# Joining the drain of the attention loop with the class rows' block in a vision tower kernel

## What was changed

The second block and its barrier are gone; its tiles lie in room that the prologue's weight pairs (`wpair`, `wvp`) have left free, and its semaphores are named `cl[...]`. In each engine's function the pipeline stops at step 31, and the drain's stages follow one by one, written with `at(stage, b)`, with the class rows' steps between them. `org` no longer alternates strictly between the PSUM tiles `big` and `scores`, but follows the list `turned`. `base` goes tile by tile over both halves, each as soon as its `org` tile is split. `sizes` does one tile per step from step 18 on, and the last two tiles in the drain. The bias `bo` is loaded to 32 rows rather than 128, and earlier.

```diff
-def unrolled(eng, stages):
+def unrolled(eng, stages, end=None):
...
+def at(stage, b):
+
+    stage(b, b // 2, b % 2)
...
+            late = wpair[:].rearrange("p a j t k -> p (a j t k)").bitcast(F32)
...
+            turned = [big, big, scores, big, scores, big, scores, big]
+            freed = [0, 1, 0, 2, 3, 4, 5, 6]
...
                     unrolled(sp, [(turn_h, 1), (turn_l, 1), (store, -3), (load, 4), (bias_rows, 0), (quant_out, -1),
-                                  (quant_in, 1), (ffn_in, 0), (store_pair, -4)])
-                    sp.dma_start(bo[:], dram["bo"].partition_broadcast(P)).then_inc(s["bo"], 16)
+                                  (quant_in, 1), (ffn_in, 0), (store_pair, -4)], B)
+                    sp.wait_ge(s["bo3"], 48)
+                    sp.dma_start(bo[:B, :], dram["bo"].partition_broadcast(B)).then_inc(s["bo"], 16)
+                    at(store, B - 3)
...
+                    rows_of("w1", "q1")
+                    at(store_pair, B - 1)
+                    for odd in range(2):
+                        sp.wait_ge(s[f"stored{odd}"], 16 * (B // 2))
+                    rows_of("w3", "q3")
...
+                    at(turn_o, B - 2)
+                    at(turn_p, B - 1)
+                    pe.wait_ge(cl["qrep"], 1)
+                    pe.wait_ge(s["p"], B)
+                    pe.wait_ge(s["cs"], B)
+                    for t in range(2):
+                        pe.transpose(scores[:, t, :], cs[:, 1].rearrange("p b h -> p (b h)")[:, t * P:(t + 1) * P], ident[:])
...
+                    at(mean_x, B - 4)
+                    at(out_bias, B - 2)
+                    at(out_a, B - 2)
+                    at(values_a, B - 1)
+                    at(out_b, B - 2)
+                    at(values_b, B - 1)
...
+                    org(0)
+                    at(turn_o, B - 1)
+                    class_values(0, 10)
+                    at(mean_x, B - 3)
+                    at(out_bias, B - 1)
+                    at(out_a, B - 1)
+                    at(out_b, B - 1)
...
+                    class_values(10, 18)
+                    at(mean_x, B - 2)
+                    class_values(18, B)
+                    org(1)
...
+                    org(5)
+                    pe.wait_ge(cl["xlcTl"], 1)
+                    base(0, 1)
+                    pe.wait_ge(cl["qrs"], 1)
+                    pe.matmul(m8[:B, 64:64 + EXPERTS], qr, w["keys"], start=True, stop=True).then_inc(cl["sr"], 1)
+                    base(1, 2)
+                    org(6)
+                    base(2, 4)
+                    org(7)
+                    base(4, 6)
...
+                    base(7, KT)
...
                     def sizes(b, turn, k):
 
-                        if isinstance(b, int) and b >= B - KT:
-                            for first, name, count in ((0, "org", KT), (KT, "down", KT), (KT + RT, "up", RT)):
-                                if 2 * (b - B + KT) == first:
+                        if b >= KT + 6:
+                            t = b - KT - 6
+                            for first, name, count in ((0, "org", KT), (KT, "down", KT), (KT + RT, "up", 2)):
+                                if t == first:
                                     act.wait_ge(s[name], 16 * count)
-                            for t in range(2 * (b - B + KT), 2 * (b - B + KT) + 2):
-                                after(act, s["size"], t)
-                                act.activation(junk, w["ffn"][:, 2 + t, :], ACT.Abs, accum_out=topcol[:, t:t + 1]).then_inc(s["size"], 1)
+                            size(t)
...
+                    at(residual, B - 1)
+                    at(stats_1, B - 1)
+                    at(mean_out, B - 3)
+                    dve.wait_ge(cl["spread"], 1)
+                    dve.tensor_copy(scale[:], class1[:, 0:4]).then_inc(cl["scale"], 1)
+                    at(low_1, B - 2)
                     org(0)
+                    rest(0)
...
-                    dve.wait_ge(s["base"], 2)
+                    dve.wait_ge(cl["base"], 1)
                     dve.scalar_tensor_tensor(x1c, y[:B, :], scale[:B, 3:4], x1c, ALU.mult, ALU.add)
```

More of the change, by code:

```diff
@@ L107, in pipeline @@
         step(i // unroll, i % unroll, True)
-def unrolled(eng, stages):
+def unrolled(eng, stages, end=None):
     offsets = [offset for _, offset in stages]
-    for i in range(-max(offsets), B - min(offsets)):
+    for i in range(-max(offsets), B - min(offsets) if end is None else end):
         for stage, offset in stages:
@@ L687, in attend_phase, with dead @@
             vnew, means = small[:, 256:256 + P + 2 * HEADS], qkv[:, 2, 0:KT]
+            HB = T // HEADS
+            late = wpair[:].rearrange("p a j t k -> p (a j t k)").bitcast(F32)
+            place = [0]
+            def dead(n, rows=P):
+                place[0] += n
+                return late[:rows, place[0] - n:place[0]]
+            z = dead(2 * KEYS).rearrange("p (t k) -> p t k", t=2)
+            ztmp = dead(2 * KEYS).rearrange("p (t k) -> p t k", t=2)
+            pc = dead(2 * P).rearrange("p (t r) -> p t r", t=2)
@@ new lines, in attend_phase @@
+            spare = wvp[:].rearrange("p a t k -> p (a t k)").bitcast(F32)
+            t32, onesr = spare[:B, 0:D], spare[0:1, D:D + P]
+            sel = free[:EXPERTS, 2560:2560 + RT * P].rearrange("e (j p) -> e j p", j=RT)
+            turn = xT[:].rearrange("p a b -> p (a b)")
+            xlcT, meanT = (turn[:, k * KT * B:(k + 1) * KT * B].rearrange("p (t b) -> p t b", t=KT) for k in range(2))
+            m8, scale = small, carried["scale"]
+            class0 = scores[:, 0:4, :].rearrange("p a b -> p (a b)")
@@ L768, in _ @@
                     sp.wait_ge(s["down"], 16 * KT)
[L769 to L774, removed]
+                    sp.wait_ge(s["up"], 32)
+                    sp.wait_ge(s["up2"], 32)
+                    sp.wait_ge(cl["cls"], 16)
+                    sp.wait_ge(cl["wT"], 16 * (2 * KT + 2))
                 @block.tensor
@@ L904, in _, with org @@
                                   (out_bias, -2), (project_v, 0), (score1, 0), (out_a, -2), (values_a, -1), (out_b, -2),
-                                  (values_b, -1)])
+                                  (values_b, -1)], B)
+                    def org(kt):
+                        if kt == 0:
+                            pe.wait_ge(s["org"], 16 * KT)
+                            pe.wait_ge(s["pT"], B)
+                        elif kt == 2:
+                            pe.wait_ge(cl["aoc"], 2)
+                        after(pe, cl["olow"], freed[kt])
+                        for o in range(KT):
+                            last = pe.transpose(turned[kt][:, o, :], w["raw_org"][:, o, kt * P:(kt + 1) * P], ident[:])
+                        last.then_inc(cl["orgt"], 1)
@@ new lines, in class_values @@
+                    def class_values(first, end):
+                        pflat = pc.rearrange("p t r -> p (t r)")
+                        if first == 0:
+                            pe.wait_ge(cl["pc"], 1)
+                            pe.matmul(acc, vce.rearrange("a e h -> a (e h)"), pcc.rearrange("p t r -> p (t r)"), start=True,
+                                      stop=False, skip_group_check=True)
+                        for b in range(first, end):
+                            last = pe.matmul(acc[:, b * HEADS:(b + 1) * HEADS], vall[:, b, 0:HD, :].rearrange("p e h -> p (e h)"),
+                                             pflat[:, b * HEADS:(b + 1) * HEADS], start=False, stop=(b == B - 1),
+                                             skip_group_check=True)
+                        if end == B:
+                            last.then_inc(cl["oc"], 1)
@@ new lines, in base @@
+                    def base(first, end):
+                        for kt in range(first, end):
+                            pe.wait_ge(cl["olow"], kt + 1)
+                            for half in range(2):
+                                cols = slice(half * 512, half * 512 + 512)
+                                hi, lo = (w["org_pair"](kt, part, half) for part in range(2))
+                                pe.matmul(y[:B, cols], carried["xlcTh"][:, kt, :], hi, start=(kt == 0), stop=False)
+                                pe.matmul(y[:B, cols], carried["xlcTh"][:, kt, :], lo, start=False, stop=False)
+                                last = pe.matmul(y[:B, cols], carried["xlcTl"][:, kt, :], hi, start=False, stop=(kt == KT - 1))
+                        if end == KT:
+                            last.then_inc(cl["base"], 1)
@@ new lines, in _ @@
+                    at(mean_x, B - 4)
[4 more added lines that the diff above has]
+                    at(values_b, B - 1)
+                    pe.wait_ge(cl["z"], 1)
+                    for t in range(2):
+                        pe.transpose(scores[:, 2 + t, :], z[:, t, 0:P], ident[:])
+                        last = pe.transpose(classp[:, t * P:(t + 1) * P], z[:, t, T:T + 1], ident[:])
@@ new lines, in _ @@
```

(160 more changed lines are left out.)

369 lines of the change are left out of this document (113 added, 256 removed).

## The computation

```python
h = _L0_tok_ref(log_dt, Lambda, x, 1024)
h = concatenate([broadcast(cls_tok), h], axis=1)      # row 0 is the class row
h = h + _L0_attn_ref(_layernorm(h), ...)
h = h + _L0_ffn_ref(_layernorm(h), W_org, lora_down, lora_up, lora_keys, Wq)
h = h + _L1_attn_ref(_layernorm(h), eta)
h = h + _L1_ffn_ref(_layernorm(h), w1, b1, w3, b3)
...
# in _L0_attn_ref
attn = softmax(q k^T) / sqrt(128)
out = (attn v) @ Wo_w.T + Wo_b
# in _L0_ffn_ref
base = einsum('bsi,oi->bso', x, W_org)
coeffs = softmax((x.mean(axis=1) @ Wq.T) @ lora_keys.T / sqrt(128))
delta = einsum('be,bser,ero->bso', coeffs, einsum('bsi,eir->bser', x, lora_down), lora_up)
return base + delta
```

## Where the time went without the edit

| | us |
|---|---|
| time, median of 3 runs (1802.02 to 1807.2) | 1802.78 |
| the profiled execution's own time | 1801.74 |
| its span in the profile | 1800.0 |
| TensorE (PE) busy | 1644.6 |
| VectorE (DVE) busy | 1435.2 |
| ScalarE (ACT) busy | 816.2 |
| GpSimd (POOL) busy | 169.4 |

### Its profile

One profiled execution on the slowest core, in us unless ns is written; L12 is line 12 of the kernel. 1 busy time (PEld: TensorE's weight loads), 2 busy tenths in 40 slices (PEclk: granted clock), 3 DMA queues, 4 the chain that ended last, 5 costly groups with the idle time before them and its releaser, 6 DMA issues.

```text
span 1800.0 us, 35661 instructions
## 1 busy us (share of the span) xinstructions
PE 1644.6 (91%) x13867; PEld 1083.6 (60%) x13931; DVE 1435.2 (80%) x3038; ACT 816.2 (45%) x1338; POOL 169.4 (9%) x416
## 2 busy tenths in 40 slices
PE   2488889999999578999999999999999999999987
PEld 1377778888887465555655556555565555655543
DVE  7999779999998553687878878788787887877877
ACT  6699658888888621132332323323233232332321
POOL 1000022222221100000000000000000000000000
PEclk7688979999999668999999999999999999999998
DMA  1163668999998263142342423424234243243411
GB/s 50 35 177 94 141 167 239 247 248 244 250 261 208 100 144 94 41 100 66 77 101 60 109 64 72 103 59 105 71 69 107 59 97 78 65 110 60 89 42 39
DMA packets 349148, 204.23 MB, mean 113 GB/s; under 512 B 299360, under 2 KB 321136, under 8 KB 349040
## 3 DMA queue, kind: packets, MB, share of 16 engines
q1 hardware_dynamic: 348736, 202.64, 46.1%
q10 hardware_dynamic: 304, 0.13, 0.1%
HBM read 59.78 MB, written 71.64 MB: 73 GB/s over the span
## 4 chain that ended last, share of the span: by engine, by line
PE 56%; DVE 3%; DMA 1%; issue 1%; ACT 0%; POOL 0%; DVEq 0%; SPq 0%
PE tw_h L1673 6%; PE tw_y L1663 6%; PE tw_y L1662 6%; PE tw_y L1664 6%; PE tw_h L1741 6%; PE tw_ubank L1650 3%; PE tw_ubank L1651 3%; PE tw_ubank L1652 3%; PE tw_y L1729 3%; PE tw_y L1730 3%; PE tw_y L1731 3%; PE tw_r L1709 1%; PE tw_r L1705 1%; PE tw_gram L1682 1%; PE tw_gram L1684 1%; PE tw_gram L1683 1%
## 5 line engine op out<-in xcount | busy, mean ns | idle before, releaser
L1865 ACT ACTIVATE tw_q<-tw_yb 128x1024 bf16<-128x1024 f32 x32 | 33.8, 1057 | 429.1 <-DVE tw_yb L1562 429.1
L1892 POOL TENSOR_TENSOR tw_s<-tw_v,tw_mhalf 128x1 f32<-128x1 f32 x32 | 48.6, 1519 | 753.4 <-DVE tw_v L1573 753.4
L1673 PE MATMUL tw_h<-w_quant,tw_qT 128*128 128x512 bf16 x481 | 110.7, 383 | 6.2 <-DMA tw_qT<-tw_q 3.5
L1741 PE MATMUL tw_h<-w_quant,tw_q2T 128*128 128x512 bf16 x481 | 110.9, 383 | 3.7 <-DMA tw_q2T<-tw_q 2.1
L1837 ACT ACTIVATE tw_hb<-tw_hb 128x1024 f32<-128x1024 f32 x32 | 33.8, 1057 | 154.3 <-DVE tw_hb L1984 154.3
L265 PE MATMUL tok_out<-w_ffn,tok_g 128*128 128x256 f32 x192 | 66.3, 431 | 36.5 <-DVE w_ffn L413 24.7
L2028 DVE TENSOR_SCALAR tw_sums<-tw_rrs 1x1 f32 (+1 forms) x32 | 4.5, 141 | 116.5 <-PE tw_ubank L1711 116.5
L1662 PE MATMUL tw_y<-w_ffn,tw_xT 128*128 128x512 f16 x256 | 97.3, 380 | 0.0
L1663 PE MATMUL tw_y<-w_ffn,tw_xT 128*128 128x512 f16 x256 | 97.3, 380 | 0.0
L1729 PE MATMUL tw_y<-w_ffn,tw_uTh 128*128 128x512 f16 x256 | 97.2, 380 | 0.0
L1664 PE MATMUL tw_y<-w_ffn,tw_xT 128*128 128x512 f16 x256 | 97.2, 380 | 0.0
(11 more groups left out here) (589 smaller groups left out, 4914.7 us busy)
## 6 DMA issues: line engine op xcount, KB each, us to landing
x_scratch<-tok_st SPq DMA_DIRECT2D x64, 256.0 KB, 4.3
x_scratch<-w_quant SPq DMA_DIRECT2D x32, 512.0 KB, 3.4
xp_scratch<-w_quant SPq DMA_DIRECT2D x32, 512.0 KB, 5.3
tw_x<-x_scratch SPq DMA_DIRECT2D x32, 512.0 KB, 4.6
out<-tw_ob SPq DMA_DIRECT2D x32, 512.0 KB, 5.1
w_quant<-x_scratch SPq DMA_DIRECT2D x19, 512.0 KB, 4.7
w_ffn<-in_L_ffn_w SPq DMA_DIRECT2D x32, 256.0 KB, 3.9
w_ffn<-x_scratch SPq DMA_DIRECT2D x8, 512.0 KB, 5.1
```

The lines of the kernel that those rows point to most:

```text
L1673: last = pe.matmul(h[:, cols], qT[:, kt, :], w["w1"][:, kt, cols], start=(kt == 0), stop=(kt == KT - 1))
L1741: last = pe.matmul(h[:, cols], q2T[:, kt, :], w["w3"][:, kt, cols], start=(kt == 0), stop=(kt == KT - 1))
```

## Forecast, written ahead of the run

No engine was full from 598 to 696 us; TensorE's 65.13 us set the floor. Chain to 645 us plus some 31 us ended near 677, gaining 19 us: 1783 us predicted, between 1774 and 1794.

## Measured

Run time went down by 1.0%.

The changed kernel takes 1784.79 us, median of 5 runs (1781.56 to 1791.6), against 1802.78 us before (5 runs, 1801.08 to 1807.2): ratio 0.9898, 95% interval 0.988 to 0.9917. That is 18.0 us less, where 20 were forecast, and lies in the range of 1774 to 1794 us. The profiled execution took 1781.56 us, the shortest of the five.

The account below looks back on a forecast made before the run.

Parts of the forecast that it names:

- What bounds the stretch: From 598 us to the class block's end at 696: no engine full, TensorE's 65.13 us the floor, at most 33 us gained.
- The sum: Drain and class rows: chain to about 645 us, then some 31 us on TensorE, ending near 677 instead of 696.
- The clock: TensorE's granted clock in drain and class work: end nearer 684 us at 0.50 throughout, nearer 672 at 0.71.
- The product tile by tile: Class rows' output product starts tile by tile, not after all eight weight tiles; VectorE had idled 3.80 us for it.
- The border: Between drain and class block, VectorE idle 5.61 us; one border with its bias load is dropped.
- The sizes: Six of eight size operations left in the drain move into the loop, expected to cost nothing to 2 us there.
- The way to slower: Class steps delay the drain's last residuals, nothing won; sizes lengthen ten loop steps by 0.8 us each: about 1811 us.

## Afterwards

### Why the prediction was right

The main cause of the gain is that the class rows' work runs inside the drain's idle times. With everything of the change kept, but the drain's stages put before the class rows' steps on TensorE, VectorE and ScalarE, the kernel took 1800.91 us instead of 1784.79: 16 of the 18 us are gone (by the ratios to the kernel before, 0.9978 and 0.9898, four fifths). The stage from image 29's residual, the addition that ends its attention, to the first instruction of the last phase took 99.44 us in the trace before, 93.74 us in that serial form and 75.24 us after the change.

- **What bounds the stretch.** The forecast said that no engine is full there, and that TensorE's 65 us of work in 98 us set the floor, so that at most 33 us were to be had. After the change TensorE is busy 66.21 of 79 us, and 34.53 of 38 from 598 to 636 us, where it was 15.27. The last phase began 21.3 us earlier (675.00 us, before 696.31), about two thirds of the 33.
- **The sum, right in part by luck.** It put the chain through the class values and the output product near 645 us; in the profiled execution that product's sum was ready at 641.96 us and the normalized class rows at 645.13. It then counted some 31 us for TensorE's remaining work, to end at 677. That work took 24.8 us, to 669.92, at a granted clock of 0.79; and the last addition and the closing of the block, for which the sum had no term, took 5.1 us, to 675.00. The two errors nearly cancelled.
- **Where the gain lies.** The 24.2 us won in the stage are 18.5 from the overlap, 5.61 from the border between the blocks, 3.67 from a shorter drain (33.14 to 29.47 us; with the sizes alone moved in the kernel before it was already 3.6 us shorter), less 2.72 for the longer closing and 0.87 for a class part that ran no faster in serial form. That split takes the serial form's class order as it is; a better serial order would, as an estimate, move up to 6 us from the overlap to the earlier start of the product.
- **The clock.** The forecast left the end between 672 us and 684 us by TensorE's granted clock, from 0.71 as in the class block before down to 0.50. From 598 to 677 us it was 0.68 on average: 0.56 up to 636 us, with 0.50 from 620 to 640, and 1.00 from 657 to 672. The lines below, of TensorE's timeline after the change, show the product's matmuls at both levels: they follow each other at 0.42 us up to 657 us and at 0.21 after it. The Trainium skill, page "TensorE: Matmul & The Clock Gate", Part 1, states that matmuls of 512 columns follow each other at 215.7 ns at full clock and 426.7 ns at half; the trace agrees, with 0.21 and 0.42 us.

```profile
655.74 0.63 PE L1012 MATMUL at_y<-w_ffn,c_xlcTh 128*32 128x512 f16 x1
656.17 0.63 PE L1013 MATMUL at_y<-w_ffn,c_xlcTh 128*32 128x512 f16 x1
...
657.53 0.38 PE L1014 MATMUL at_y<-w_ffn,c_xlcTl 128*32 128x512 f16 x1
657.75 0.38 PE L1012 MATMUL at_y<-w_ffn,c_xlcTh 128*32 128x512 f16 x1
```

- **The product tile by tile.** It was counted as a gain, and is one: with the product of the class rows and `W_org` started only after all eight tiles, the stage took 81.57 us, 6.33 more, and the kernel 1789.82 us, 5.0 more, though the intervals of the times overlap. The 6.33 us are more than the 3.80 us that VectorE waited for the product before. In that run the product took 14.6 us from start to end, its first 13 matmuls at half clock, 0.42 us apart.
- **The border, a term that was mis-sized.** The forecast counted its 5.61 us as dropped. An early bias load in the kernel before shrank the wait to 3.33 us, so 2.3 us of it were the load. In what was left SyncE waited 2.0 us for the drain's last store to land, so the closing of the block itself is an estimate of 1.3 to 1.8 us. Load and store now run beside the class work, but the closing did not go away: VectorE's wait at the end grew from 1.05 to 3.77 us, since two sets of semaphores are now cleared one after the other. With one set it is 1.64 us.
- **The sizes, a term that was mis-sized.** Nothing to 2 us was forecast for moving six of these operations from the drain into the loop. Between the residuals of images 17 and 29 the loop grew by 2.5 us in the profiled execution, the shortest of the five, and by 4.8 to 6.1 us in three more joined kernels with the same loop. With the spread sizes alone in the kernel before it grew by 4.8 us, of which the stage gave 2.5 back, and the time did not differ (ratio 1.0005, 0.9987 to 1.0024). The reading was wrong too: the row of the kernel before from 540 to 560 us, in which ScalarE has 1.86 us free of 20, holds hardly any sizes, as these begin at 558.70 us; with two per step, from 551.5 to 573.9 us, ScalarE has 1.08 us free of 22.4. And I had not looked at TensorE, which runs at 19.48 of 20 us in that row. With the spread sizes alone TensorE's granted clock falls to about 0.86 in four of the twelve steps between these images, and such a step grows by 1.25 us, from 11.34 to 12.59 us.
- **The way to slower.** It was that the class steps delay the last residuals so that nothing is won, and that the sizes add 8 us to the loop. Both came in part: the last residual began 24.79 us after image 29's, rather than 20.01, and the loop grew as just said. But little hung on that residual: of what follows from it, VectorE waited 1.32 us for the last image's normalized rows, and straight after it still 0.40 us for the class values.

### What to carry to other kernels

Where a pipeline's drain leaves every engine half idle, the work of the next stage is worth more inside the drain than behind it, even if it has to be written out stage by stage; the joined block that kept the serial order won only 5.7 of the 24.2 us in this stretch. Before moving work from such a drain into a loop, look at the engine that is full in the loop, not only at the one that does the work. A wait at a border can hold a load and a store as well as the closing, and here only these were hidden when the border went: read the wait at the end as well.

### What the runs showed of the hardware that was not expected

From 620 to 640 us of the changed kernel TensorE was busy 19.28 of 20 us, with transposes, class values of 8 columns and a few matmuls of 512, and was granted a clock of 0.50 all through; being busy did not bring full clock back there. In the kernel before it was busy 10.00 of 10 us from 650 to 660 us, at 0.50 too. The Trainium skill, page "TensorE: Matmul & The Clock Gate", Part 1, tells that half rate goes with an idle engine and full rate with a busy one; these stretches, busy by the profile's measure, do not fit that, and the measurement decides.

In the loop the clock was 1.00 from 300 to 580 us before the change. With one more ScalarE operation per step, in the kernel before with the spread sizes alone, TensorE was busy 11.89 of 12.40 us in a longer step and granted 0.86 on average, and four of the twelve steps between images 17 and 29 were so; in the profiled execution of the changed kernel it was two. TensorE waits 0.25 to 0.29 us for VectorE in each of these steps, but also in longer steps at 1.00, so the wait alone does not bring the fall. Nor does a fall need the spread sizes: the two kernels without them that were changed elsewhere, by the early bias load and by the sizes put back late, show one such step each, at 0.84 from 579 to 590 us. The loop length varied from 137.1 to 140.6 us between five traces with spread sizes, where three without took 134.6 to 136.0.

The closing of a block of engines was not a fixed price: by VectorE's wait it was 1.05 us where the class rows' set alone was cleared, 1.64 us for one joint set, 3.77 us for two sets in turn.
